# Another order of steps in an eight-core attention and FFN kernel: statistics before the merge, casts and loads in pieces, a third buffer for bands of P, local scores evicted by ScalarE alone

**Trace summary.** One profiled execution on the slowest core, in us unless ns is written; L12 is line 12 of the kernel. 1 busy time (PEld: TensorE's weight loads), 2 busy tenths in 40 slices (PEclk: granted clock), 3 DMA queues, 4 the chain that ended last, 5 costly groups with the idle time before them and its releaser, 6 DMA issues.

```text
span 748.8 us, 16321 instructions; the slowest of 8 cores (741.8 to 748.8 us)
## 1 busy us (share of the span) xinstructions
PE 606.8 (81%) x5664; PEld 318.1 (42%) x5664; DVE 375.3 (50%) x888; ACT 348.8 (47%) x507; POOL 283.5 (38%) x305
## 2 busy tenths in 40 slices
PE   1858999939999976899993789794789888888960
PEld 0423545514444433465562455453344444444420
DVE  4313455521266537525453463523477777777740
ACT  3424565624565544455552466463344545444330
POOL 2288688400011111164443432235433636362231
PEclk9989999978999997999985899998799999999886
DMA  8969655760456698867879998577625465542210
GB/s 208 198 154 183 195 173 205 130 111 25 113 148 173 148 230 262 258 210 212 252 252 314 283 280 210 122 180 214 145 79 156 142 177 154 164 140 83 85 56 28
DMA packets 51949, 128.32 MB, mean 171 GB/s; under 512 B 14264, under 2 KB 15544, under 8 KB 51292
## 3 DMA queue, kind: packets, MB, share of 16 engines
q1 hardware_dynamic: 42684, 97.31, 44.0%
q0 software_dynamic: 8752, 29.89, 18.4%
q10 hardware_dynamic: 432, 0.08, 0.1%
HBM read 90.03 MB, written 49.81 MB: 187 GB/s over the span
## 4 chain that ended last, share of the span: by engine, by line
PE 51%; DMA 20%; DVE 11%; issue 6%; ACT 4%; POOL 2%; SPq 2%; DVEq 0%; ACTq 0%; POOLq 0%
PE ps L523 20%; PE ps L535 11%; PE ps L656 8%; DMA rx<-xs 5%; DMA rw<-wv 4%; PE ps L626 3%; DMA rx<-pcimg 3%; PE ps L550 2%; DMA mzimg<-ry 2%; DVE rw L868 2%; DMA cimg<-rs 2%; DVE stt L859 2%; PE ps L639 2%; DVE ry L893 2%; DMA rx<-plimg 1%
## 5 line engine op out<-in xcount | busy, mean ns | idle before, releaser
L523 PE MATMUL ps<-ry,rw 128*128 128x512 f16 x960 | 226.4, 388 | 3.9 <-ACT rv L957 3.0
L523 PEld LDWEIGHTS ps<-ry,rw 128*128 128x128 f16 x960 | 91.6, 100 | 106.5 <-issue 12.6
L535 PE MATMUL ps<-rw,ry 128*128 128x512 f16 x448 | 109.0, 393 | 8.0 <-DMA rw<-wv 8.0
L928 ACT COPY rk<-ps 112x1024 f16<-112x1024 f16 x64 | 64.5, 1007 | 32.0 <-PE ps L550 31.8
L1177 POOL TENSOR_TENSOR ry<-ry,rx 128x1024 f32<-128x1024 f32 x16 | 37.5, 2346 | 104.3 <-ACT rx L1042 104.3
L656 PE MATMUL ps<-rw 128*128 128x512 f16 x256 | 71.7, 431 | 0.0
L1112 POOL CAST ry<-rx 128x528 f16<-128x528 f32 x16 | 10.2, 639 | 159.9 <-ACT rx L983 159.9
L535 PEld LDWEIGHTS ps<-rw,ry 128*128 128x128 f16 x448 | 41.8, 100 | 59.6 <-issue 18.5
L656 PE MATMUL ps<-rq,rw 128*128 128x512 f16 x256 | 63.5, 393 | 0.0
L957 ACT CAST rv<-ps 128x512 f16<-128x512 f32 x56 | 32.5, 583 | 64.7 <-PE ps L535 56.4
L949 ACT ACTIVATE rk<-ps,cst 128x512 f16<-128x512 f32 x56 | 38.2, 682 | 31.6 <-PE ps L523 31.5
(11 more groups left out here) (122 smaller groups left out, 950.2 us busy)
## 6 DMA issues: line engine op xcount, KB each, us to landing
rx<-xs SPq DMA_DIRECT2D x27, 512.0 KB, 4.6
rk<-vimg SPq DMA_DIRECT2D x60, 224.0 KB, 4.7
ry<-xs SPq DMA_DIRECT2D x16, 512.0 KB, 5.2
out<-ry POOLq DMA_DIRECT2D x16, 512.0 KB, 3.0
plimg<-ry SPq DMA_DIRECT2D x16, 452.0 KB, 5.4
pcimg<-rw SPq DMA_DIRECT2D x16, 452.0 KB, 5.6
vimg<-rv SPq DMA_DIRECT2D x28, 256.0 KB, 3.6
simg<-rs SPq DMA_DIRECT2D x32, 224.0 KB, 2.9
```

The source lines that it names most:

```text
L523: mm = e.matmul(ps[:, bank * 512:(bank + 1) * 512], weights[:, wof:wof + 128], ry[:, slot * 4096 + ic * 512:slot * 4096 + (ic + 1) * 512], ...
L535: mm = e.matmul(ps[:, bank * 512:(bank + 1) * 512], ry[:, yo:yo + 128], rw2[:, half * 4096 + ic * 512:half * 4096 + (ic + 1) * 512], start ...
L928: e.copy(sv(rk, PT + (n % 2) * 2048 + half * 1024, [1, 1024], np_=WK), ph[0:WK, bank * 1024:(bank + 1) * 1024]).then_inc(S("pt_evicted"), 1)
```

**Timings so far.**

| what | value |
|---|---|
| time, median of 3 runs | 752.08 us |
| the profiled execution | 750.39 us, span of its slowest core 748.8 us |
| spans of the cores | 741.8 to 748.8 us, mean granted clock 0.912 to 0.922 |
| busy over the span | PE 606.8, DVE 375.3, ACT 348.8, POOL 283.5 us |
| chain that ended last | PE 51%, DMA 20%, DVE 11%, issue 6%, ACT 4% |
| 140 to 180 us | PE busy 26.95 of 40 us, clock 0.83, DMA 0.57 |
| 180 to 220 us | PE 40.00, ACT 22.57, POOL 2.19 of 40 us, DMA 0.44 |
| 260 to 300 us | PE 28.72 of 40 us, clock 0.87, DMA 0.93 |
| 380 to 420 us | PE 24.47 of 40 us, clock 0.62, DMA 0.90 |
| 500 to 520 us | PE 11.49 of 20 us, DMA 0.68 |
| 600 to 640 us | PE 34.71, DVE 30.78, ACT 17.90 of 40 us, clock 0.96 |
| one tile of the tail | 12.2 us (618.85 to 631.03 us, from one line 893 to the next) |

**Computes.**

```python
def attn(x, ...):
    q, k, v = split(x @ qkv_w.T + qkv_b)            # heads of 64
    qs = einsum('bhnd,od->bhno', q, scale_embed)
    for i, o in enumerate(OFFSETS):                 # 44 distances
        qk = sum(q * shift(k, o), -1)
        lg_i = qk / 8 * (1 + qs[..., i]) + pos_bias[i]   # NEG where pos < o
    p = softmax(lg)
    out = sum_i p_i * shift(v, o_i) * if_gain
    return (out * sigmoid(x @ gate_w.T + gate_b)) @ out_w.T + out_b

def ffn(x, ...):                                    # W from tensor-train factors
    real = x_re @ W_re.T - x_im @ W_im.T + bias_re
    imag = x_re @ W_im.T + x_im @ W_re.T + bias_im
    return concatenate([real, imag], -1)

x = x + layernorm(attn(layernorm(x)))
x = x + layernorm(ffn(layernorm(x)))
```

**Change tried.** K chunks of the first two groups of tiles come before the first V chunks, and the normalisations are spread anew. The weights wg, wo and wb are loaded at other steps, and the cast of wo is issued in four transfers instead of one. Bands of P are loaded into three buffers in turn (the third is the V staging buffer) instead of two. The P times V of the first local tile moves into the last step of the middle phase. In the tail, VectorE takes the FFN statistics before the merge and multiplies by the gate last, and ScalarE copies the turned tile before it evicts the FFN output of the tile before. Both halves of the local scores are copied out of PSUM by ScalarE; VectorE copied one of them before.

```diff
@@ -83,13 +83,10 @@
 def norm_steps():
 
     at = {}
-    tt = 4
-    for g, n in enumerate((4, 6, 7, 7)):
-        for i in range(n):
-            p = 16 * g + i * 16 // n
-            for kind, d in (("ln1", 0), ("ln2", 1), ("ln3", 3)):
-                at.setdefault(p + d, []).append((kind, tt, 0))
-            tt += 1
+    for tt in range(4, 28):
+        p = 2 * (tt - 4) if tt < 8 else 9 + (tt - 8) * 11 // 4
+        for kind, d in (("ln1", 0), ("ln2", 1), ("ln3", 2 if tt < 8 else 3)):
+            at.setdefault(p + d, []).append((kind, tt, 0))
     return at
 
 
@@ -142,7 +139,13 @@
     for g in range(NG):
         for i in range(16):
             yield from norms.get(16 * g + i, ())
-            if i < 8:
+            if g < 2:
+                c = 16 * g + i
+                if c < 16:
+                    yield "k", c // 8, c % 8
+                else:
+                    yield "v", (c - 16) // 2, c % 2
+            elif i < 8:
                 yield "k", g, i
             elif g < 3:
                 yield "v", 4 * g + (i - 8) // 2, i % 2
@@ -150,8 +153,8 @@
                 yield "q", g, i - 8
             if g >= 4:
                 yield from local_steps(16 * (g - 4) + i)
-            if g == 6 and i >= 8 and i % 2:
-                yield "wg", (i - 9) // 2, 0
+            if g == 6 and i == 9:
+                yield "wg", 0, 0
 
 
 def middle_phase():
@@ -160,38 +163,52 @@
         w, i = (t - 128) // 4, t % 4
         if t < 112 and t % 2 == 0:
             yield "v", 12 + (t - 48) // 4, (t - 48) // 2 % 2
-        if t >= 128 and i % 2 == 0:
-            yield "g", 3 + w // 4, (w % 4) * 2 + i // 2
-        if t >= 128 and i == 0:
-            yield "cpv", w, 0
-        if t >= 128 and i % 2 == 0:
-            yield "turn", w + 1, i // 2
+        if 0 <= w < 15:
+            if i % 2 == 0:
+                yield "g", 3 + w // 4, (w % 4) * 2 + i // 2
+            if i == 0:
+                yield "cpv", w, 0
+            if i % 2 == 0:
+                yield "turn", w + 1, i // 2
+        elif w == 15 and i == 0:
+            yield "turn", 16, 0
+            yield "g", 6, 6
+            yield "turn", 16, 1
+            yield "cpv", 15, 0
+            yield "lpv", 0, 0
+            yield "g", 6, 7
         yield from local_steps(t)
         yield from class_steps(t)
+        if t in (48, 56, 64):
+            yield "wg", (t - 40) // 8, 0
         if t == 100:
             yield "pload", 0, 0
             yield "pload", 1, 0
-        if t == 113:
-            yield "wb", 0, 0
         if t == 114:
             yield "vload", 0, 0
             yield "vload", 1, 0
+        if t == 117:
+            yield "edges", 0, 0
+            yield "pload", 2, 0
         if t == 127:
             yield "turn", 0, 0
             yield "turn", 0, 1
-            yield "wo", 0, 0
-            yield "pload", 2, 0
+            yield "pload", 3, 0
             yield "vload", 2, 0
             yield "vload", 3, 0
         if t >= 128 and i == 3:
-            yield "pload", w + 3, 0
+            yield "pload", w + 4, 0
             yield "vload", w + 4, 0
-            if w >= 14:
-                yield "scale", w + 2, 0
+            if w in (13, 14):
+                yield "scale", w + 3, 0
+        if t == 136:
+            yield "wo", 0, 0
         if t == 150:
             yield "factors", 0, 0
-        if t == 160:
+        if t == 156:
             yield "bias", 0, 0
+        if t == 164:
+            yield "wb", 0, 0
 
 
 def build_program():
@@ -313,7 +330,7 @@
 
 
     def rows_at(n):
-        return (rt, 0) if n % 2 == 0 else (rxh, 4096)
+        return ((rt, 0), (rxh, 4096), (rv, 0))[n % 3]
 
     def v_place(n):
         return n if n < 2 else 2 + (n - 2) % 4
...
@@ -379,17 +396,20 @@
             buf, at = rows_at(n)
             if n < 2:
                 w.wait_ge(S("pl_made"), 2 * NQ)
+            elif n == 2:
+                w.wait_ge(S("vstored0"), 16 * 14)
+                w.wait_ge(S("vstored1"), 16 * 14)
             if n < 16:
                 w.wait_ge(S(f"pc_stored{n % 2}"), 16 * (n // 2 + 1))
                 img, row = "pcimg", n * 128
             else:
                 local_stored(w)
                 img, row = "plimg", (n - 16) * 128
-            w.wait_ge(S("p_turned"), 2 * (n - 2) + 2)
+            w.wait_ge(S("p_turned"), 2 * (n - 3) + 2)
             for k in range(2):
                 e.dma_start(out=sv(buf, at, [1, PROW], p0=k * 64, np_=64),
                             in_=bass.AP(t[img], (row + k * 64) * PROW, [[PROW - 1, 64], [1, PROW]])
-                            ).then_inc(S(f"prows{n % 2}"), 16)
+                            ).then_inc(S(f"prows{n % 3}"), 16)
 
         def load_v(n):
             buf, at = v_at(n)
@@ -496,11 +516,11 @@
 
         for tt in range(4):
             x_again(tt)
-        load_rows(19)
+        load_rows(20)
         load_v(20)
         for s in range(NQ + 3):
-            if s + 4 < NQ:
-                load_rows(20 + s)
+            if s + 5 < NQ:
+                load_rows(21 + s)
             if s + 5 < NQ:
                 load_v(21 + s)
             if 4 <= s < NQ:
...
@@ -648,6 +668,9 @@
                 p, n = PAIR[kind, a, b]
                 w.wait_ge(S(f"pair{p}_evicted"), n)
                 pv_blocks(a, 4 + 2 * p, S(f"pair{p}_full"))
+            elif kind == "lpv":
+                w.wait_ge(S("pair0_evicted"), PEND[0])
+                pv_blocks(16, 4, S("pv_full"))
 
         def proj(src, weights, wrow, b, half, full):
             dst = ps[:, (b + half) * 512:(b + half + 1) * 512]
...
@@ -740,15 +760,6 @@
                     w.wait_ge(S(f"proj{pb}_full"), n + 1)
                 e.tensor_copy(sv(ry, (g % 4) * 4096 + (a % 4) * 128, [512, 8], [1, 128]),
                               sv(ph, 3072, [128, 8], [1, 128])).then_inc(S("y1_ready"), 1)
-            elif kind == "loc" and b == 0:
-                p, n = PAIR[kind, a, b]
-                s = a % 2
-                w.wait_ge(S(f"pair{p}_full"), n + 1)
-                if a >= 2:
-                    w.wait_ge(S(f"rows{s}"), rows_stored(a - 2))
-                e.tensor_copy(sv(rs, s * ROW + b * 8 * WK, [WK, 2], [2 * WK, 4], [1, WK]),
-                              sv(ps, (4 + 2 * p) * 512, [512, 2], [WK, 4], [1, WK])
-                              ).then_inc(S(f"pair{p}_evicted"), 1)
             elif kind == "lsoft":
                 s = a % 2
                 T, (qb, qo) = TL[s], QL[a % 4]
...
@@ -899,14 +908,15 @@
                 e.reciprocal(sc(30), sc(30)).then_inc(S("x1_rstd"), 1)
                 w.wait_ge(S("x1_rstd"), tt + 1)
                 e.tensor_scalar(sc(31), sc(28), sc(30), -1.0, ALU.mult, ALU.mult).then_inc(S("x1_shift"), 1)
-            if s + 1 < NQ:
-                merge(s + 1)
-                gate(s + 1)
             if 0 <= s - 2 < NQ:
                 tt = s - 2
                 halves(6, 32, "ffn", tt)
                 w.wait_ge(S("ffn_var"), tt + 1)
                 e.tensor_scalar(sc(84), sc(44), -1.0, None, ALU.mult).then_inc(S("ffn_mean"), 1)
+            if s + 1 < NQ:
+                merge(s + 1)
+            if 0 <= s - 2 < NQ:
+                tt = s - 2
                 w.wait_ge(S("ffn_root"), tt + 1)
                 e.reciprocal(sc(46), sc(46)).then_inc(S("ffn_rstd"), 1)
                 w.wait_ge(S("ffn_rstd"), tt + 1)
@@ -914,6 +924,8 @@
                 w.wait_ge(S("z_scaled_mean"), tt + 1)
                 e.tensor_scalar(sc(47), sc(84), sc(46), sc(80 + tt % 4), ALU.mult, ALU.add
                                 ).then_inc(S("ffn_shift"), 1)
+            if s + 1 < NQ:
+                gate(s + 1)
 
     def scalar_program(e):
         w = Side(e)
@@ -961,7 +973,7 @@
                     w.wait_ge(S("gates_made"), gi - 1)
                     e.activation(TH[gi % 2], src, AF.Tanh, bias=gbc[:, b:b + 1], scale=0.5
                                  ).then_inc(S(f"proj{bank}_evicted"), 1)
-            elif kind == "loc" and b == 1:
+            elif kind == "loc":
                 p, n = PAIR[kind, a, b]
                 s = a % 2
                 w.wait_ge(S(f"pair{p}_full"), n + 1)
@@ -1007,11 +1019,6 @@
         turned_evicted(17, 0, 2)
         turned_evicted(17, 1, 2)
         for s in range(NQ + 3):
-            if 0 <= s - 2 < NQ:
-                tt = s - 2
-                w.wait_ge(S("turned"), 28 + tt + 1)
-                w.wait_ge(S("ffn_full"), 2 * (tt - 1))
-                e.copy(XT[tt % 2], ph[:, 3072:4096]).then_inc(S("xt_evicted"), 1)
             if 0 <= s - 1 < NQ:
                 tt = s - 1
                 w.wait_ge(S("out_var"), tt + 1)
@@ -1034,6 +1041,13 @@
                 tt = s - 2
                 w.wait_ge(S("ffn_var"), tt + 1)
                 e.activation(sc(46), sc(45), AF.Sqrt, bias=epsc).then_inc(S("ffn_root"), 1)
+            if 0 <= s - 1 < NQ:
+                tt = s - 1
+                w.wait_ge(S("turned"), 28 + tt + 1)
+                w.wait_ge(S("ffn_full"), 2 * (tt - 1))
```

(26 more changed lines are left out.)

**Estimate beforehand.** Before the tail TensorE's waits for data were taken to bind, in the tail a loop of evictions, then TensorE's own work. 752 - 19 - 21 - 4 - 5 = 703 us, range 686 to 723.

**After the run.** The edit saved 4.2% of the run time.

The changed kernel took 0.9582 of the time before, 95% interval 0.9495 to 0.9669: 723.76 and 719.44 us, against 751.99 to 755.15 us and one run of 763.78 us of the kernel before. The gain is about 31 us.

The account below looks back on a forecast made before the run.

Parts of the forecast that it names:

- The tail: Last stretch: FFN statistics before the merge and ScalarE's copy before the eviction save 1.3 us on 15 tiles, 19 us.
- The x tiles near 140 us: Near 140 us: casting wo in four pieces behind the local softmax frees x loads and TensorE's normalisation waits, 21 us off.
- The start: First phase: K for the second group ahead of V covers most of the 8.0 us wait for wv, 4 us off.
- Weight loads and the third buffer: Spread wg loads, later wo and wb, and a third buffer for bands of P: 5 us together, an estimate.
- Scores on ScalarE: Local tiles: the first half's copy moved to ScalarE costs 1.1 us for each of 16 tiles there; counted as nothing.

**Why the prediction was right on the time and wrong on its terms.**

The forecast was 703 us, with 686 to 723 us as the range, and faster. Measured: 0.9582 of the time before, about 721 us, at the far end. The gain was 31 us and not 49. The main cause is the new order in the tail, which shortened a list of steps that VectorE walks, and its round trips to ScalarE, by 1.0 us a tile: 14 us over 15 steps. The time fell into the range although three of the terms missed their size: the forecasts for the tail, the cast and the start were too high by 4, 13 and 3 us, the one that was put at nothing gave 2.7 us, and the fourth was not measured by itself. The range, which reached 20 us above the forecast, took the rest up. That the tail's term came near is luck in part, as the wait that it was read from was not what the change saved.

**The tail: the main cause, right in sign, 14 us where 19 were forecast, and for another reason in the main.** The forecast read that TensorE stood 25.3 us in the tail for ScalarE's copy of the turned tile, took the removal of that wait as the gain, and expected TensorE's own work of 10.5 us a tile to bind next. The tail's new order alone gave 15 us (739.94 us beside 755.22 us, ratio 0.9799), and its steps went from 12.06 us (180.9 / 15) to 11.15 us; in the changed kernel they are 11.11 us (166.7 / 15). TensorE's own work did not bind: it still waited, 23.0 us in the tail. The engine that sets the steps is VectorE, after the change by a test and before it by its waits. It is busy for 60.9 of 80 us before and 65.1 of 80 us after, which looks like room. But from 600 to 680 us it waits for little beside ScalarE's tiny square roots: for its own results, once for TensorE (0.2 us, before) and, after the change, 1.2 us for x tiles. VectorE's waits in that stretch, of the kernel before:

```profile
DVE stt L890 <- ACT stt L1018: 5.9, 6, 1.0
DVE stt L899 <- ACT stt L1024: 3.2, 6, 0.8
DVE stt L915 <- DVE stt L911: 1.7, 7, 0.2
DVE stt L911 <- ACT stt L1036: 1.6, 7, 0.2
...
DVE stt L859 <- PE ps L656: 0.2, 1, 0.2
```

and of the changed kernel, where line 899 is what 890 was and 908 what 899 was:

```profile
DVE stt L899 <- ACT stt L1025: 3.9, 8, 0.5
DVE stt L908 <- ACT stt L1031: 3.4, 7, 0.5
DVE stt L925 <- DVE stt L921: 2.1, 7, 0.6
DVE ry L902 <- DMA ry<-xs: 1.2, 2, 1.1
```

No row after the change names TensorE. Over all 15 steps VectorE waits for TensorE for 3.5 us before and 2.1 us after on the mean of the cores, mostly in the first steps and the last, so that TensorE, which had a granted clock of 0.94 from 600 to 680 us before and 1.00 after, can have given 1.4 us of the 14 us there. A step is VectorE's list of instructions plus these round trips. Before, the square root of the output statistics stood in ScalarE's queue behind the FFN eviction (628.29 us) and the copy of the turned tile, as the timeline of the kernel before shows:

```profile
629.40 1.00 ACT L1014 COPY rw<-ps 128x1024 f16<-128x1024 f16 x1
629.45 0.21 DVE L862 BATCH_NORM_AGGREGATE stt<-stt 128x2 f32<-128x12 f32 x1
630.29 0.30 ACT L1018 ACTIVATE stt<-stt,cst 128x1 f32<-128x1 f32 x1
630.69 0.16 DVE L890 RECIPROCAL stt<-stt 128x1 f32<-128x1 f32 x1 [1.04 <-ACT stt L1018]
```

VectorE waited about 1.0 us for it, and another 0.2 us for that of the FFN. So the forecast was right that the copy in ScalarE's queue cost time; it did so by holding up VectorE and not TensorE. After, the eviction starts as the statistics of the output begin, the copy is done long before, the root follows its statistics at once, and the FFN root is taken during the merge. A step of the changed kernel (start, us, instruction, idle time and releaser in brackets), with the FFN eviction at 608.63 us between the first two lines:

```profile
606.58 1.01 ACT L1048 COPY rw<-ps 128x1024 f16<-128x1024 f16 x1 [0.45 <-PE ps L704]
...
610.39 0.21 DVE L871 BATCH_NORM_AGGREGATE stt<-stt 128x2 f32<-128x12 f32 x1
610.69 0.29 ACT L1025 ACTIVATE stt<-stt,cst 128x1 f32<-128x1 f32 x1 [0.86 <-DVE stt L871]
...
611.09 0.16 DVE L899 RECIPROCAL stt<-stt 128x1 f32<-128x1 f32 x1 [0.49 <-ACT stt L1025]
```

The last wait is 0.49 us where the kernel before had 1.04 us. Start by start, the step of 12.17 us (618.52 to 630.69 us, before) and that of 11.15 us (599.94 to 611.09 us, after) differ in three places: 0.54 us from the aggregate of the output statistics to the reciprocal behind it; 0.28 us at the FFN's square root, which is now taken during the merge; and 0.20 us behind the merge, where the multiplication by the gate had to wait for the merge's result and now another instruction stands. Together they are the 1.02 us. Two runs of the changed kernel bear out that VectorE sets the step: with TensorE's transposes moved out of the way the steps stayed at 11.1 to 11.2 us, and with one more instruction of 0.69 us on VectorE they grew by 0.59 us. The Trainium skill, "Perfetto Trace Analysis", section "Identifying the Most-Contended Engine", says that matmul busy time is a bad measure of how close TensorE is to its peak, that its room is better judged by its weight loads among others, and that the engine with the highest occupancy is to be optimised first. This case agrees: from 600 to 680 us TensorE's matmuls show 70.3 of 80 us and its weight loads 35.1 us, VectorE 65.1 us, and VectorE was the one that set the time after the change.

**The x tiles near 140 us: 21 us forecast, 7.8 us measured.** Two errors. First, the forecast charged the cast with the whole 25.3 us in which TensorE waited for normalised tiles. These were two waits, and one is the start of the kernel, before any tile is there. The timeline of TensorE in the kernel before has both:

```profile
12.23 1.01 PE L576 MATMUL ps<-idb,rt 128*128 128x128 f16 x8 [12.23 <-ACT rt L941]
...
167.94 1.01 PE L576 MATMUL ps<-idb,rt 128*128 128x128 f16 x8 [13.05 <-ACT rt L941]
168.75 5.49 PE L523 MATMUL ps<-ry,rw 128*128 128x512 f16 x16
```

With the cast in pieces alone the second is gone and the first phase is 14.9 us shorter: the wait of 13.05 us, and 1.9 us of the 16 matmuls behind it, which ran at a lower granted clock (5.49 us instead of 3.62 us; the clock from 140 to 180 us was 0.83, and 1.00 with the pieces). Second, the forecast held the place where the pieces land to be free, as the transfer engines were busy for 44% there. They slowed the scores' stores and gathers (6.2 to 6.3 us to come back instead of 5.1 to 5.2 us, on the mean of the cores), and the local tiles took 134.7 us instead of 129.2 us; with no cast in that place they took 130.5 us, at the same short first phase. The whole kernel with the pieces alone gained 7.8 us (ratio 0.9896). The pieces themselves took 8.5 us each at the median in the changed kernel.

The Trainium skill, "DMA: Bandwidth & Descriptors", section "SWDGE vs HWDGE vs iDMA", says of each transfer engine that GpSimd's transfers and those of the other issuing engines feed different queues inside it, between which it alternates in a round. The rows agree as far as they go: one cast of 2048 KB in flight put three loads of x at 20.4 us, where they take 4.6 us at the median of the whole kernel. That the transfers shared the engines in turns is not seen in them.

**The start: 4 us forecast, none measured.** K ahead of V was to cover the 8.0 us wait for wv. It did, and put waits for x tiles in its place: alone it took 0.999 of the time before (0.9961 to 1.0019), with 36.5 us of waits for normalised tiles in 7 waits on its slowest core instead of 25.3 us in 2. From 20 to 60 us the transfer engines are busy for 0.82 to 0.83 in both kernels; the order of the matmuls changes which of the pending loads is missed and not when they are all there. The step that failed was to put 4 us on this exchange: the forecast named its cost ("x tiles must now come sooner") and sized it too low. That the load of the transfer engines is the reason is read from the busy share and was not tested.

**Weight loads and the third buffer: 5 us forecast, 2 us seen where they act most, and not separated.** The stretch ahead of the first residual sum became 5.4 us shorter and that of the class tiles 2.7 us, but the stretch of the gates became 6.3 us longer, 1.8 us in all; part of the shift between the stretch of the gates and the one ahead of the first residual sum is P times V of the first local tile, which moved ahead of the last chunk of G. In the stretch of the gates the transfer engines are busy for 0.98 from 460 to 500 us, with a load of wb of 2048 KB that used to lie ahead of it. None of the runs of one part shows these three differences, though without the early cast, when a load of wo of twice the bytes came into it, the stretch of the gates also grew, by 7.1 us. The local tiles became 3.6 us shorter, where the pieces of the cast (5.5 us more) and the scores on ScalarE (4.4 us less) would make them 1.1 us longer; the other 4.7 us may be the spread loads of wg. None of this was tested by itself.

**Scores on ScalarE: nothing forecast, 2.7 us gained.** Alone it took 0.9964 (0.9939 to 0.9988), and the local tiles took 4.4 us less. VectorE's copy stood in its queue behind the softmax of another tile. The forecast priced the copy at 1.1 us on ScalarE, by VectorE's own 1.09 us; ScalarE makes it in 0.90 us. It put at nothing what TensorE would save, 12.9 us of waits for VectorE's copies that became 7.9 us for ScalarE's.

**The sum.** By their ratios, on 752 us, the runs of one part give 15.1 us (tail), 7.8 us (cast), 0.8 us (K first) and 2.7 us (scores), together 26.4 us of 31.4 us. The rest, 5 us, is within the interval of the changed kernel's ratio (6.5 us to either side); the parts that were not run alone lie in it.

**What to carry to other kernels.**

An engine that is 81% busy can be what sets a loop: look at what it waits for. If hardly a row of its waits names a busier engine, and the rest are short round trips for a scalar, its list is likely the loop; one more instruction on it tests that. Then a gain comes from shortening the list or the round trips, not from the waits it makes on the busiest engine. Before a total of waits is charged to one cause, look at when each of them stood; a start-up wait of 12 us hides well in a sum of two. A large transfer moved away from one stage is charged again by the stage that gets it, and a mean busy share of 44% was no promise that it is free.

**What the runs showed of the hardware.**

A square root of 128x1 values on ScalarE, between an aggregate and a reciprocal on VectorE, costs VectorE 0.70 us from the start of the aggregate to that of the reciprocal (610.39 to 611.09 us), 0.49 us of it idle, while the root itself takes 0.29 us; two of these make 9% of a step of 11.15 us in idle time. A statistics instruction of 128x512 float16 values from SBUF, listed with 0.69 us, delayed what followed by 0.60 us. The four pieces of the cast, 512 KB each as the profile counts them, landed in 8.5 us at the median beside other traffic, and the single one of 2048 KB in 25.2 us, so that splitting it gave no bandwidth (four times 8.5 us are 34.0 us); what it changed was who had to wait.
